# An eight-core transformer kernel: first attention scores taken twice, its softmax maxima turned by small products, and weight preparation moved between engines

**Profile.** One profiled execution on the slowest core, in us unless ns is written; L12 is line 12 of the kernel. 1 busy time (PEld: TensorE's weight loads), 2 busy tenths in 40 slices (PEclk: granted clock), 3 DMA queues, 4 the chain that ended last, 5 costly groups with the idle time before them and its releaser, 6 DMA issues.

```text
span 212.1 us, 3378 instructions; the slowest of 8 cores (202.3 to 212.1 us)
## 1 busy us (share of the span) xinstructions
PE 185.7 (88%) x1336; PEld 153.5 (72%) x1336; DVE 119.3 (56%) x271; ACT 81.9 (39%) x180; POOL 50.1 (24%) x46
## 2 busy tenths in 40 slices
PE   7699799968948989977997899979994999999994
PEld 6487667646726767866666799858884778879993
DVE  2225746677976986757856353552299364054433
ACT  1123958831074640874124243501248404004331
POOL 5102898000452002499422100040000000020000
PEclk9799859999988999999769999999997556999999
DMA  5979799910000000000000000004650001200001
GB/s 124 275 133 308 195 292 296 270 40 0 0 0 0 3 0 0 0 3 0 3 0 2 0 3 0 0 3 118 131 53 0 3 0 23 76 0 3 0 0 49
DMA packets 20494, 12.76 MB, mean 60 GB/s; under 512 B 11840, under 2 KB 18880, under 8 KB 20480
## 3 DMA queue, kind: packets, MB, share of 16 engines
q1 hardware_dynamic: 16544, 10.91, 20.2%
q10 hardware_dynamic: 3936, 1.65, 3.1%
HBM read 11.25 MB, written 1.31 MB: 59 GB/s over the span
## 4 chain that ended last, share of the span: by engine, by line
PE 62%; DVE 17%; ACT 7%; DMA 6%; issue 4%; POOL 1%; POOLq 0%; ACTq 0%; DVEq 0%
PE SE L1018 11%; PE SE L1051 6%; PE O L952 5%; PE O L1110 4%; PE XY L1090 4%; PE O L1027 4%; DMA ident<-in_ident 3%; PE O L976 3%; PE SE L952 3%; PE SE L987 2%; PE SE L1077 2%; PE SE L976 2%; ACT mask L413 2%; PE XY L963 2%; PE SE L1243 2%
## 5 line engine op out<-in xcount | busy, mean ns | idle before, releaser
L952 PE MATMUL SE<-ones 128*128 128x256 f32 x122 | 31.8, 402 | 1.1 <-POOL ones L343 1.1
L952 PEld LDWEIGHTS SE<-ones 128*128 128x128 f32 x122 | 23.5, 202 | 4.0 <-POOL ones L343 1.1
L319 POOL TENSOR_TENSOR rstd<-spread_of,half_pow 128x1 f32<-128x1 f32 x12 | 7.1, 592 | 78.5 <-DVE spread_of L598 78.5
L952 PE MATMUL O<-ones 128*128 128x256 f32 x74 | 19.0, 416 | 0.0
L952 PEld LDWEIGHTS O<-ones 128*128 128x128 f32 x74 | 15.3, 210 | 3.0 <-issue 0.6
L1027 PE MATMUL O<-w_high,hid_parts 128*128 128x256 f32 x64 | 14.0, 286 | 0.8 <-DVE hid_parts L703 0.8
L1018 PE MATMUL SE<-xT_high,w_high 128*128 128x256 f32 x64 | 13.1, 286 | 0.3
L701 DVE TENSOR_TENSOR heads_out<-SE,heads_out 128x256 f32<-128x256 f32 x16 | 6.8, 425 | 11.6 <-ACT heads_out L445 11.3
L717 DVE TENSOR_REDUCE row_neg<-SE 128x4 f32<-128x1024 f32 x8 | 9.7, 1222 | 6.1 <-PE SE L1077 6.1
L466 ACT ACTIVATE big<-SE,row_neg 128x256 f32<-128x256 f32 x32 | 12.5, 489 | 1.3 <-DVE row_neg L717 1.3
L1018 PE MATMUL SE<-xT_high,w_low 128*128 128x256 f32 x64 | 12.8, 282 | 0.0
(11 more groups left out here) (235 smaller groups left out, 413.3 us busy)
## 6 DMA issues: line engine op xcount, KB each, us to landing
w_low_raw<-in_w SPq DMA_DIRECT2D x2, 1024.0 KB, 12.1
w_a<-in_w SPq DMA_DIRECT2D x1, 1024.0 KB, 13.7
w_a_q<-in_a_q SPq DMA_DIRECT2D x1, 512.0 KB, 6.7
w_a_k<-in_a_k ACTq DMA_DIRECT2D x1, 512.0 KB, 9.0
ternary_q_raw<-in_r_q SPq DMA_DIRECT2D x1, 512.0 KB, 8.4
ternary_k_raw<-in_r_k SPq DMA_DIRECT2D x1, 512.0 KB, 9.1
ternary_o_raw<-in_r_o SPq DMA_DIRECT2D x1, 512.0 KB, 9.6
w_a_v<-in_a_v SPq DMA_DIRECT2D x1, 256.0 KB, 7.5
```

The costliest lines, as they stand in the source:

```text
L319: pool.tensor_tensor(rstd[:, t:t + 1], spread_of[:, t:t + 1], half_pow[:, t:t + 1], ALU.pow).then_inc(sem[f"{p}_rstd"], 1)
L952: pe.matmul(to[:, 0:2 * P], ones[:], ones[:].rearrange("p (a n) -> p a n", a=1).to_broadcast([P, 2, P]), start=True, stop=True)
```

**Starting point.**

| what | value |
|---|---|
| time, median of 3 runs | 212.7 us (212.34 to 213.88) |
| profiled execution | 214.19 us; span of its slowest core (core 7) 212.1 us |
| spans of the other cores | core 6: 202.3 us; cores 0 to 5: 207.3 to 210.0 us |
| mean granted TensorE clock | core 6: 0.975; core 7: 0.911; cores 0 to 5: 0.931 to 0.940 |
| busy time, core 7 | PE 185.7 us (88%), DVE 119.3 us (56%), ACT 81.9 us (39%), POOL 50.1 us (24%) |
| chain that ended last, by engine | PE 62%, DVE 17%, ACT 7%, DMA 6%, issue 4% |
| chain of waits, core 7: products for q, k | start 9.45 us, 7.79 us for 32 |
| chain of waits, core 7: first and last events of the `a0` scores' stage | first scores 18.96 us, last heads back to tokens 46.55 us |
| chain of waits, core 7, 87.20 us on | 11 exponentials of r1's mask, 4.49 us, then the turned input of r1 |
| granted clock of core 7 | 25 to 30 us: 0.50; 165 to 175 us: 0.50 |
| granted clock of core 6 | 20 to 40 us: 1.00; 155 to 180 us: 1.00 |
| granted clock of cores 0 to 5 | 165 to 170 us: 0.50 in all six |

**Computes.**

```python
x = L0_attn_a_hidden_states                       # (8, 256, 256), one sequence per core
x = x + attn_a0(layernorm(x))                     # layer a0
x = x + ffn0(layernorm(x))                        # f1
x = x + attn_b0(layernorm(x))                     # b0, four heads of 64
x = x + ffn0(layernorm(x))                        # f3
x = x + retention(layernorm(x))                   # r1, ternary weights
x = x + ffn1(layernorm(x))                        # f5
x = x + differential_attention(layernorm(x))      # b1
x = x + ffn1(layernorm(x))                        # f7

def _L0_attn_a_ref(hidden_states, Wq, Wk, Wv, Wo):
    ...
    scores = jnp.einsum('bhqd,bhkd->bhqk', q, k) * SCALE
    probs = jax.nn.softmax(scores, axis=-1)
    attn = jnp.einsum('bhqk,bhkd->bhqd', probs, v)
    attn = attn.transpose(0, 2, 1, 3).reshape(B, S, HIDDEN)
    return attn @ Wo.T

def _weight_quant(w):                             # r1's q, k, v share one scale, o has its own
    scale = 1.0 / jnp.clip(jnp.mean(jnp.abs(w)), 1e-05, None)
    q = jnp.clip(jnp.round(w * scale), -1.0, 1.0) / scale
    return w + jax.lax.stop_gradient(q - w)
```

**Change tried.** In `a0`, q and k weights arrive without the doubling (half the bytes), and ScalarE writes the doubled form with four copies. The scores are taken twice: once with queries on the partitions, for the maxima alone, and once more with keys on the partitions, so that the exponentials come out already turned. The negated maxima are turned by small products padded to 32 rows, split in a high and a low part, and added to the second scores by a product with 0/1 rows (`picked`). One exponential then covers two heads with 1024 elements per partition, and no product of probabilities with the identity is left. Three pairs of PSUM banks rotate. The absolute sums of the ternary weights go from VectorE to ScalarE; the scaling and rounding of the output weights `o` goes to ScalarE as four activations; q's goes from `f1` to `b0`. Four of the twelve mask exponentials after the hadamard products move up into `b0`, and the roundings `w1_high` and `w3_high` move later. The filler products before the turned probabilities of `b1` go from 9 to 14, and the three before those of `a0` are left out.

```diff
 WARM = {"start": 6, "a0": 0, "x": 1, "a0_turned": 3, "a0_tok": 0, "a0_att": 2, "a0_y": 0, "f1": 2, "b0": 7,
         "b0_turned": 4, "f3": 1, "r1": 7, "r1_half": 0, "r1_first": 1, "r1_each": 0, "f5": 5, "b1": 5,
-        "b1_scores": 12, "b1_turned": 9, "b1_y": 21, "f7": 6}
+        "b1_scores": 12, "b1_turned": 14, "b1_y": 21, "f7": 6}
...
+    "scoresT": {"a0": 8, "r1": 8},
     "neg": {"a0": 8, "b0": 2},
-    "exp": {"a0": 32, "b0": 8, "b1": 2},
-    "scoresT": {"r1": 8},
+    "exp": {"a0": 8, "b0": 8, "b1": 2},
...
-        row_neg = sb("row_neg", [P, 2 * TILES, 2, TT])
+        row_neg = sb("row_neg", [P, TILES, TT, STRIP])
+        head_rows, low_half = sb("head_rows", [P, QUADS]), sb("low_half", [P, 1])
...
+        picked = w2_high[0:2 * STRIP, 0:2, :].rearrange("p a (i n) -> p (a i) n", n=P)
+        neg_high, neg_rows = ret_high[0:2 * STRIP], ret_low[0:2 * STRIP]
...
+        PAIRS = (SE[:, 0:2, :], XYP[:], SE[:, 2:4, :])
+        QK_BANKS = {"a0": ((XB, YB), (SE[:, 2, :], SE[:, 3, :])), "r1": ((SE[:, 0, :], SE[:, 2, :]), (SE[:, 1, :], SE[:, 3, :]))}
...
+            act.wait_ge(*sem.at("ones", 2))
             load_table(ACT.Exp)
+            for n, w in enumerate(("a0_q", "a0_k")):
+                act.wait_ge(*sem.at(f"{w}_in", 16))
+                for c in range(CT):
+                    of = single[n][:, c, :].rearrange("p (h a d) -> p h a d", a=1, d=DIM).to_broadcast([P, HEADS, 2, DIM])
+                    copy(W[w][:, c, :].rearrange("p (h a d) -> p h a d", a=2, d=DIM), of, "a0_twice")
             x_turned("a0")
             heads_high("a0")
+            act.wait_ge(*sem.at("low_in", 48))
+            for i in range(QUADS):
+                copy(picked[:, i, :], ones[0:2 * STRIP, :], "picked", scale=head_rows[0:2 * STRIP, i:i + 1])
...
+            def neg_turned(o):
+                act.wait_ge(*sem.at("a0_negT", o + 1))
+                copy(neg_high[:, o, :], O0[0:2 * STRIP, 0:S], "a0_neg_high")
+
+            def exp(n, pair):
+
+                act.wait_ge(*sem.at("a0_scoresT", n + 1))
+                act.activation(probs[:, n // 2, 2 * (n % 2):2 * (n % 2) + 2].rearrange("p i k t -> p i (k t)"), PAIRS[pair], ACT.Exp).then_inc(sem["a0_exp"], 1)
...
+            neg_turned(0)
+            exp(0, 1)
+            exp(1, 2)
+            neg_turned(1)
+            exp(2, 2)
+            exp(3, 0)
+            out_of(0)
+            neg_turned(2)
+            exp(4, 0)
+            exp(5, 1)
+            out_of(1)
+            neg_turned(3)
+            exp(6, 2)
+            exp(7, 0)
+            out_of(2)
+            out_of(3)
             att_turned(0)
-            out_of(TILES - 1)
             att_turned(1)
 
             x_turned("f1")
+            act.wait_ge(*sem.at("r1_in", 16 * 7))
+            for j, n in enumerate("qkvo"):
+                w = joined(r1_raw[n][:])
+                act.activation(big[:, 4096 + 1024 * j:4096 + 1024 * j + w.shape[-1]], w, ACT.Abs, scale=0.5 if n in "qk" else 1.0, accum_out=abs_sum[:, j:j + 1]).then_inc(sem["abs_sum"], 1)
...
-            act.wait_ge(*sem.at("w1_in", 16))
-            copy(joined(up_high["w1"][:]), joined(up_raw["w1"][:]), "w1_high")
             mask_exps(range(0, 4))
 
...
-            act.wait_ge(*sem.at("w3_in", 16))
-            copy(joined(up_high["w3"][:]), joined(up_raw["w3"][:]), "w3_high")
+            act.wait_ge(*sem.at("w1_in", 16))
+            copy(joined(up_high["w1"][:]), joined(up_raw["w1"][:]), "w1_high")
...
+            mask_exps(range(4, 8))
...
+            act.wait_ge(*sem.at("w3_in", 16))
+            copy(joined(up_high["w3"][:]), joined(up_raw["w3"][:]), "w3_high")
+
+            o_raw, o_steps = joined(r1_raw["o"][:]), "r1_o_scaled"
+            act.wait_ge(*sem.at("mean_cols", 5))
+            act.wait_ge(*sem.at("ret_inverse", 1))
+            act.activation(o_raw, o_raw, ACT.Identity, scale=ret_scale[:, 3:4], bias=round_cols[:, 0:1]).then_inc(sem[o_steps], 1)
+            act.wait_ge(*sem.at(o_steps, 1))
+            act.activation(o_raw, o_raw, ACT.Relu, bias=round_cols[:, 1:2]).then_inc(sem[o_steps], 1)
 
             x_turned("f3")
             for n in range(2):
                 hadamard_high(n)
-            mask_exps(range(4, HEADS))
+            mask_exps(range(8, HEADS))
...
+            act.wait_ge(*sem.at(o_steps, 2))
+            act.activation(o_raw, o_raw, ACT.Relu, scale=-1.0, bias=round_cols[:, 2:3]).then_inc(sem[o_steps], 1)
+            act.wait_ge(*sem.at(o_steps, 3))
+            act.activation(joined(ternary["o"][:]), o_raw, ACT.Identity, scale=-1.0, bias=round_cols[:, 3:4]).then_inc(sem["r1_o_ternary"], 1)
...
+            def maximum(n, pair):
                 dve.wait_ge(*sem.at("a0_scores", n + 1))
-                dve.tensor_reduce(row_neg[:, n], SE[:, 2 * (n % 2):2 * (n % 2) + 2, :].rearrange("p u (q k) -> p u q k", q=TT), AX.X, ALU.max,
+                dve.tensor_reduce(row_neg[:, n // 2, :, 2 * (n % 2):2 * (n % 2) + 2].rearrange("p t u -> p u t"), PAIRS[pair].rearrange("p u (q k) -> p u q k", q=TT), AX.X, ALU.max,
                                   negate=True).then_inc(sem["a0_neg"], 1)
 
-            def probs_turned(n):
-                dve.wait_ge(*sem.at("a0_pT", n + 1))
-                if n >= 4:
-                    dve.wait_ge(*sem.at("a0_pv", n // 2 - 1))
-                dve.tensor_copy(probs[:, n // 2 % 2, 2 * (n % 2) + 1, :, :], YB.rearrange("p (k t) -> p k t", k=TT)).then_inc(sem["a0_pT_dve"], 1)
+            def neg_low(o):
+
+                dve.wait_ge(*sem.at("a0_neg_high", o + 1))
+                dve.scalar_tensor_tensor(out=neg_rows[:, o, :], in0=neg_high[:, o, :].bitcast(F32), scalar=low_half[0:2 * STRIP, 0:1],
+                                         in1=O0[0:2 * STRIP, 0:S], op0=ALU.mult, op1=ALU.add).then_inc(sem["a0_neg_rows"], 1)
...
-            units = 2 * TILES
-            maximum(0)
-            maximum(1)
-            for n in range(units):
-                if n + 2 < units:
-                    maximum(n + 2)
-                probs_turned(n)
-                if n == units - 2:
-                    dve.wait_ge(*sem.at("f0_scaled", CT))
-                    divided(0)
-                if n == 3:
-                    dve.wait_ge(*sem.at("f0_sums", 1))
-                    dve.scalar_tensor_tensor(out=W["f0"][:], in0=O0[:, 0:C].rearrange("p (a c) -> p a c", a=1).to_broadcast([P, CT, C]), scalar=-1.0 / C,
-                                             in1=W["f0"][:], op0=ALU.mult, op1=ALU.add).then_inc(sem["f0_centred"], 1)
-            abs_sums("qk")
+            queries_low("a0", 0)
+            keys_low("a0", 0)
+            dve.wait_ge(*sem.at("ones", 2))
+            maximum(0, 0)
+            queries_low("a0", 1)
+            maximum(1, 1)
+            keys_low("a0", 1)
+            neg_low(0)
+            maximum(2, 2)
+            maximum(3, 0)
+            maximum(4, 0)
+            neg_low(1)
+            maximum(5, 1)
+            maximum(6, 1)
+            neg_low(2)
+            maximum(7, 2)
+            neg_low(3)
+            dve.wait_ge(*sem.at("f0_scaled", CT))
+            divided(0)
+            dve.wait_ge(*sem.at("f0_sums", 1))
+            dve.scalar_tensor_tensor(out=W["f0"][:], in0=XB[:, 0:C].rearrange("p (a c) -> p a c", a=1).to_broadcast([P, CT, C]), scalar=-1.0 / C,
+                                     in1=W["f0"][:], op0=ALU.mult, op1=ALU.add).then_inc(sem["f0_centred"], 1)
             divided(1)
-            abs_sums("vo")
-            dve.wait_ge(*sem.at("abs_sum", 4))
-            dve.tensor_scalar(abs_sum[:, 0:2], abs_sum[:, 0:2], 0.5, None, ALU.mult).then_inc(sem["abs_halved"], 1)
             residual("a0", OB, False)
 
             dve.wait_ge(*sem.at("a0_res", TT))
             raw_start("f1")
-            weight_means()
-            scale_ternary("q")
-            round_ternary("q")
+            dve.wait_ge(*sem.at("r1_in", 16 * 7))
             dve.tensor_tensor(norm_root[:, 0, :], normw[:], normw[:], ALU.mult).then_inc(sem["norm_sq"], 1)
...
-            scale_ternary("k")
-            round_ternary("k")
+            weight_means()
+            scale_ternary("q")
+            round_ternary("q")
             scale_ternary("v")
-            round_ternary("v")
...
-            scale_ternary("o")
+            scale_ternary("k")
...
-            round_ternary("o")
+            round_ternary("k")
             dve.wait_ge(*sem.at("b0_pv", 2))
             dve.tensor_copy(attT[:, 1, :], SE[:, 2, 0:S]).then_inc(sem["b0_attT"], 1)
+            round_ternary("v")
...
-            def probs_turned(n):
-
-                if n:
-                    pe.wait_ge(*sem.at("a0_pT_act", n))
-                    pe.wait_ge(*sem.at("a0_pT_dve", n))
-                for u in range(2):
-                    for q in range(TT):
-                        pe.wait_ge(*sem.at("a0_exp", 4 * n + 2 * u + q + 1))
-                        for kt in range(TT):
```

(160 more changed lines are left out.)

98 lines of the change are left out of this document (36 added, 62 removed).

**After the run.** The edit cost 6.4% of the run time.

The kernel after takes 227.33 us (median of 4 runs, 225.20 to 228.31) against 213.29 us before; the ratio is 1.064 with a 95% interval of 1.054 to 1.074. It is slower by 14 us, and the forecast of 204.0 us was wrong in sign.

A forecast was written before the change was run, and what follows sets the result against it. TensorE was taken to carry most of the chain. Terms: 212.7 - 0.5 - 1.8 - 1.3 - 3.9 = 205.2 us; likeliest case, clock fully held, 203.5 us; stated forecast 204.0 us, range 199.5 to 209.0 us.

The forecast's parts named there:

- TensorE heavier: 9.2 and 1.6 us against 10.4 us: First attention: second scores 9.2 us and maxima 1.6 us replace 10.4 us of turning products; stage -0.5 us.
- The clock of that stage: First attention: core 7 lost time at half clock before; stage 1.5 us shorter than there, about 1 us longer than on unaffected cores.
- the longer row of dependent steps in the first attention leaves TensorE idle: Strongest way to slower: clock drops there for ten microseconds and in the seventh layer as before, 215.5 us; slower 0.03.
- Two exponentials in one instruction and a lighter ScalarE: First attention: eight long exponentials of about 1 us replace 32 short ones (12.5 us), so ScalarE gets lighter.
- Doubling the weights delays the first products by about 0.6 us.: Start of first attention: first products about 0.6 us later, yet first scores start after three groups instead of five.
- Second layer, -1.8 us: Second layer: bias added by 56.2 us, VectorE reached the residual at 58.01 us after q's rounding, which leaves: -1.8 us.
- Four mask exponentials moved off the path ahead of the fifth layer, -1.3 us: Before r1: four exponentials leave the chain, 1.69 us; rounding of `o` gives 0.4 us back: -1.3 us.
- The 0.4 us to be given back at the fourth layer: Part of the masks term: rounding of `o` ahead of the turned f3 input costs 0.4 us.
- Five more fillers ahead of the seventh layer's turning: Seventh layer: fillers fill about 2.3 of 3.05 us idle; if the clock holds -5.8 us, two chances in three; -3.9 us weighed.
- the seventh layer's full -5.8 us: Seventh layer with clock held: turnings and products 7.0 us instead of 12.1 us, and 0.7 us more behind.

**Why the prediction was wrong.**

**The main cause.** The loss lies in the first attention, and it has two parts. The second scores, and the padded products that add the maxima to them, put more work on TensorE than the turning products that they replace; and that work, done in strips of 32 rows and padded blocks of 64, ran at a granted clock of 0.50 (1.2 GHz). It fell at 25.5 to 30 us and was back to stay at 60 to 64 us, in five cores without a break and in three with one of 3 to 4 us, while TensorE was busy 10.00 us of 10 (core 4, 30 to 50 us). The stage ended at 64.2 us instead of 43.4 us (medians of the cores). With the first attention alone put back the kernel took 0.985 times the kernel before (0.972 to 0.998), at a clock of 1.00 between 31 and 60 us in seven cores of eight. With the padded products alone left out it took 209.1 us. With 26 full-array float32 products of ones put among the scores, 1.06 us for two, the clock was 1.00 in every core and the time about the same (1.069 times before, for 1.064): the clock gave back what the fillers cost.

**The sizes of the two parts.** A unit of second scores (two heads) at full clock takes 1.73 us, 13.8 us for eight, and the 64 turning products that they replace took 8.1 us by starts: 5.7 us more. Turning the maxima adds 4 x 0.56 = 2.2 us. That makes 7.9 us more TensorE time at 2.4 GHz. Two runs check it. With 13 fillers (0.63 us each but the last, 8.1 us in all), one core kept the full clock, and its stage, from first scores to last heads on tokens, took 40.7 us: 32.6 us without them. With 26 fillers (1.06 us for two, 13.7 us in all) every core kept it, and the stage took 46.3 us: again 32.6 us. The kernel before took 25.0 us for it in six of eight cores, which leaves 7.6 us for the work; the kernel after took 46.2 to 48.6 us, so half clock cost 13.6 to 16.0 us. These are estimates from those traces. At the median the stage grew by 22.1 us (25.0 to 47.1) and began 1.3 us earlier, which is the 20.8 us by which it ended later.

**Step by step.**

- *"TensorE heavier: 9.2 and 1.6 us against 10.4 us", the stage 0.5 us shorter.* This step failed, on both sides. I priced a unit of second scores at 1.15 us, as 0.7 us for a unit of scores and 0.11 us for each padded product. A padded product took 0.21 us, and the eight score products, which the padded ones now split in two, took 0.87 us together, not 0.7 us. And I compared it with 10.4 us for the 64 turning products, read on core 7, where two of the eight groups of turning products ran at half clock (1.87 and 1.90 us by starts, the other six 0.93 to 1.10 us); on core 4, at full clock, the eight took 8.1 us. The Trainium skill's page "TensorE: Matmul & The Clock Gate" says in its Part 3, "The mechanism", that weight loads overlap products in flight only when their row groups differ. The padded pair looks like it: four strip products take 0.44 us and two padded ones 0.42 us, and the load of the second begins 0.11 us behind the first product. The sixth layer does not: its products all use 128 rows, each with a load of its own, and start 0.12 us apart. So the price of 0.21 us is measured, and its cause is open.
- *The clock of that stage.* The forecast treated half clock as an accident of two cores of eight, and looked for its risk in idle time: "the longer row of dependent steps in the first attention leaves TensorE idle". This failed too, and it is the larger part. TensorE was hardly idle, 1.9 us of 48.6 us by the waits (core 4), and lost its clock all the same. With fillers of 32 rows, as many and as wide as the full ones, it was busy 10.00 of 10 us at a clock of 0.50, and the kernel took 245.9 us; with fillers of 128 rows of zeros the clock was 1.00 (but for 3.5 us in one core) and the time 223.9 us. So, at the same number and width of fillers, the clock went by how many rows of the array they use, not by whether the engine is busy, nor by whether they hold ones or zeros. Rows are not all of it: with the padded products widened from 64 to 128 rows the clock was still 0.50 for nearly all of the stage and the time 225.2 us, and why these do not count like float32 fillers is open. With the padded products left out, the clock still fell but came back after 7 to 10 us. The same page of the Trainium skill, section "What's actually happening", has the gate set by how busy TensorE has been recently; the trace agrees only if busy means more than the busy time of the records. The trace before held a sign: in the fifth layer, whose scores are strips of 32 rows too, seven of eight cores fell to 0.50 between 99.8 and 103.2 us, for 7 us, and core 4 was busy 8.00 of 8 us from 100 to 108 us at a mean of 0.57. No run isolates the rows there, and core 4's TensorE had stood idle 1.0 of the 4 us before.
- *Two exponentials in one instruction and a lighter ScalarE.* True in size (1.02 us for 1024 elements per partition, eight of them), and worth nothing here: ScalarE waited 21.5 us for TensorE's padded products ahead of these eight.
- *"Doubling the weights delays the first products by about 0.6 us."* Under-sized: they start at 10.3 us instead of 8.5 us (medians of the cores), because ScalarE loads its table later, behind two more DMA issues, and turns to the input only after the four doubling copies. TensorE stands still 2.2 to 3.7 us for it, and in half of the cores the first eight products then ran wholly or in part at half clock (2.5 to 3.4 us for 2.0 us). The new order of products hid this: the first scores start at 16.4 us, before at 17.7 us.
- *Second layer, -1.8 us, because VectorE comes to the residual without q's weight rounding in front of it.* Right, and a little short: -2.4 us. VectorE now waits 1.50 us for the bias. It brought more that I had not seen: TensorE stands still 0.79 us for 2.99 us ahead of the third layer, its clock there is 1.00 where it was 0.66 to 0.79 in all cores, and that layer is 1.2 us shorter.
- *Four mask exponentials moved off the path ahead of the fifth layer, -1.3 us.* Right: -1.2 us. The 0.4 us to be given back at the fourth layer did not show (7.85 against 7.80 us).
- *Five more fillers ahead of the seventh layer's turning, so that it keeps its clock: -5.8 us at two chances in three.* Mechanism half right, size wrong. Fourteen fillers cut the idle time from 3.05 to 0.89 us and the first turning ran at full clock in every core, where four of eight had it at half. But in five of eight cores the clock fell just after, in the second turning (3.68 us for 2.00), and the layer gained 0.9 us.
- *Not in the sum:* the sixth layer took 24.3 us for 23.2 us, also with the first attention put back. Its first products ran at half clock, twelve of them in 2.70 us for 1.64 us, in all eight cores (in one of eight before); that is the 1.1 us. TensorE's waits just ahead of them are the same (1.36 and 0.41 us, before 1.35 and 0.41 us), so why the clock fell is open.

All terms but the first attention come to about -4.6 us where the forecast had -7.0 us; that error alone would have left the time inside the range. (With the seventh layer's full -5.8 us the forecast's terms give 203.3 us, not the 203.5 us written there, which changes nothing.) The first attention was forecast at -0.5 us and came to +20.8 us.

**What to carry to other kernels.**

When work moves to TensorE in strips of 32 rows, price it from the starts of the same form of product in the trace, at both clocks, and ask what full-array products remain in the stretch: here the removed 128-row turning products had probably also kept the clock up, though no run adds them alone. Read a removed group's price on a core that ran at full clock. A busy share near 100% is no sign that the clock holds; read the granted clock beside it. Fillers can restore it, but on an engine that already was the bound they cost here as much as they gave back.

**What the runs showed of the hardware that I had not expected.**

- TensorE stayed at a granted clock of 0.50 for over 30 us in five of eight cores while its records show it busy nearly without a break (core 4: 10.00 us in each of two windows of 10 us).
- Products over 128 rows held the clock with zeros in both operands as well as with ones: 1.00 between 30 and 50 us in all cores. Products of the same width over 32 rows left it at 0.50.
- A padded product of 64 rows, 128 columns and 256 wide took 0.21 us at full clock between strips, where 128-row products of the same width and type took 0.12 us in the sixth layer; widening it to 128 rows changed the clock hardly and the kernel's time not (225.2 us).
